# One-time set-up work of a Swin block: from additions inside other steps to planned steps, with a single mask load per table and new priorities

## The edit

Set-up as steps of the plan, one mask load per table, other priorities.

Each piece of set-up work becomes a step of its own, done once (ONCE), with a length, a priority and needs; the first consumers need it through NEEDS and wait on its own semaphore. The weight halves for queries and keys, and those for values, are separate pieces, and so are the halves of fc1, the projection and fc2. The bias products get PSUM tiles of their own. The mask of a table is loaded once, and GpSimd adds the relative bias from that one copy. The tokens of strip 1 are loaded ahead of the tables. Modelled arrivals are later and SETUP nearly empty. Ten of the sixteen AFTER rules are gone, the SPARE rules differ, and all priorities are new.

```diff
-WARM_UPS = (26, 8)
+WARM_UPS = (28, 8)
-TURN_START = (-663191, -441902, -339685, -209086, -86387, 44974, 187202, 413027)
+TURN_START = (-309839, -472304, -340330, -250892, -134173, 25569, 48367, 366283)
 STEPS = {
...
-    "inverse_1": ("pool", 1, 1300, 1148608),
+    "inverse_1": ("pool", 1, 1300, 677123),
-    "project": ("pe", 2, 1700, -2368961), "shortcut": ("pool", 2, 1200, -1829497),
+    "project": ("pe", 2, 1700, -3015243), "shortcut": ("pool", 2, 1200, -1012671),
...
+    "qkv_biases": ("pe", 2, 2700, -3767795), "qkv_biases_out": ("dve", 1, 370, -2246415),
+    "qkv_weights_hi": ("act", 4, 600, -2912910), "qkv_weights_lo": ("dve", 4, 660, -5318852),
+    "sum_tables": ("pool", 1, 3500, -487806), "sum_late_tables": ("pool", 1, 3500, 3206296),
+    "fc1_biases": ("pe", 1, 3000, 386731), "fc1_biases_out": ("dve", 1, 370, -2852721),
+    "fc1_weights_hi": ("act", 2, 880, 1636636), "fc1_weights_lo": ("dve", 2, 960, -117135),
+    "proj_weights_hi": ("act", 1, 550, 82938), "proj_weights_lo": ("dve", 1, 600, 721311),
+    "fc2_weights_hi": ("act", 2, 670, 650237), "fc2_weights_lo": ("dve", 2, 740, 1009585),
 }
-ARRIVAL = {("statistics_1", 0): 4300, ("statistics_1", 1): 12000, ("shortcut", 0): 16000,
-           ("shortcut", 1): 19000, ("shortcut", 2): 21000}
+ARRIVAL = {("statistics_1", 0): 5300, ("statistics_1", 1): 13500, ("shortcut", 0): 21000,
+           ("shortcut", 1): 26000, ("shortcut", 2): 28500, ("qkv_biases", 0): 9900,
+           ("qkv_weights_hi", 0): 9900, ("sum_tables", 0): 14500, ("fc1_biases", 0): 18500,
+           ("fc1_weights_hi", 0): 18500, ("proj_weights_hi", 0): 18500,
+           ("fc2_weights_hi", 0): 23500, ("sum_late_tables", 0): 25000}
-SETUP = {("normalise_1", NPAIR - 1, 0): 1800, ("normalise_1", NPAIR // 2 - 1, 0): 3500,
-         ("inverse_1", 0, 0): 4800, ("normalise_1", NPAIR - 1, 2): 2800,
-         ("to_channels_1", 2, 0): 4000, ("queries_keys_45_hi", 1, 0): 2200, ("scores", 1, 0): 2600,
-         ("biased", 2, 0): 300, ("row_maxima", 1, 0): 2500, ("exponent", 1, 0): 1000,
-         ("projected", 2, 0): 1200}
+SETUP = {("inverse_1", 0, 0): 1300, ("statistics_1", 1, 0): 700, ("to_channels_1", 2, 0): 1300}
 NEEDS = {
...
+    "qkv_biases": lambda s, i: [],
+    "qkv_biases_out": lambda s, i: [("qkv_biases", 1, 0)],
+    "qkv_weights_hi": lambda s, i: [("deviation_1", 0, 0)],
+    "qkv_weights_lo": lambda s, i: [("qkv_weights_hi", i, 0)],
+    "sum_tables": lambda s, i: [], "sum_late_tables": lambda s, i: [],
...
-SPARE = {"qk": 3, "ql": 1, "v": 3, "s": 2, "pt": 1, "o": 2, "pj": 2, "yt": 3, "ny": 3, "f": 3}
+SPARE = {"ql": 3, "v": 2, "s": 3, "o": 2, "pj": 1, "ny": 2, "f": 3, "r": 1, "bq": 3}
...
             sp.dma_start(stage_b[:, 0:OF1], w_b[:, 0:OF1]).then_inc(qkv_in, 16)
+            load_tokens(sp, 1)
             sp.dma_start(rpb_sb[:, :], rpb).then_inc(bias_table_in, 16)
-            for p in range(PH):
-                sp.dma_start(score_bias[:, 0, p, :], mask[:, 0]).then_inc(bias_table_in, 16)
-            load_tokens(sp, 1)
+            sp.dma_start(score_bias[:, 0, 0, :], mask[:, 0]).then_inc(bias_table_in, 16)
...
-            for p in range(PH):
-                sp.dma_start(score_bias[:, 1, p, :], mask[:, 1]).then_inc(late_table_in, 16)
+            sp.dma_start(score_bias[:, 1, 0, :], mask[:, 1]).then_inc(late_table_in, 16)
...
+            def qkv_biases(t, i):
+                if i == 0:
+                    wait_bank("bq", 0, 0)
+                    pe.wait_ge(vec_in, 16)
+                    pe.wait_ge(qkv_in, 32)
+                biases(bank("bq", 0, 0), OQ, range(BF1 // 2 * i, BF1 // 2 * i + BF1 // 2), BETA1,
+                       qkv_bias_full)
...
                 if t == 0 and i == 2:
                     warm_up(WARM_UPS[1])
-                    pe.wait_ge(vec_in, 16)
-                    pe.wait_ge(qkv_in, 32)
-                    biases(bank(*BIAS_TILE)[:, T:], OQ, BF1, BETA1)
-                    pe.wait_ge(qkv_ready, 1)
...
-                if u == 0 and i == 2:
-                    fc2_weights_lo()
...
-            def softmax_biases(kind):
-                pool.wait_ge(bias_table_in, 16 * (PH + 1))
-                if kind:
-                    pool.wait_ge(late_table_in, 16 * PH)
-                for p in range(PH):
-                    table = windows(score_bias[:, kind, p, :])
-                    last = pool.tensor_tensor(table, table, rpb_sb[:, N * p:N * p + N].unsqueeze(1)
+            def softmax_biases(kind, done):
+                for p in reversed(range(PH)):
+                    last = pool.tensor_tensor(windows(score_bias[:, kind, p, :]),
+                                              windows(score_bias[:, kind, 0, :]),
+                                              rpb_sb[:, N * p:N * p + N].unsqueeze(1)
                                               .to_broadcast([128, NW, N]), ALU.add)
-                last.then_inc(bias_table, 1)
+                last.then_inc(done, 1)
```

More of the change, by code:

```diff
@@ new lines @@
+    "statistics_1": ("dve", 4, 520, 1931069), "deviation_1": ("dve", 1, 900, -3688204),
+    "inverse_1": ("pool", 1, 1300, 677123),
+    "normalise_1": ("pool", 4, 970, -600698),
+    "to_channels_1": ("pe", 3, 340, -622919),
+    "normed_hi_1": ("act", 3, 380, -2485385), "normed_lo_1": ("dve", 3, 480, 193839),
+    "queries_keys": ("pe", 2, 1660, -2571740), "queries_keys_45": ("pe", 2, 930, 555864),
+    "queries_keys_hi": ("act", 4, 470, -1816848), "queries_keys_lo": ("dve", 4, 540, 1623554),
@@ new lines @@
+    "queries_keys_45_hi": ("act", 2, 470, -2165960), "queries_keys_45_lo": ("dve", 2, 540, -1596428),
+    "values": ("pe", 2, 1640, 313062), "values_act": ("act", 2, 380, 211161),
+    "values_dve": ("dve", 2, 460, 354019),
+    "scores": ("pe", 6, 640, -657961), "biased": ("dve", 6, 480, 665025),
+    "row_maxima": ("dve", 6, 480, -628087), "subtract_max": ("pool", 6, 800, 1656810),
+    "exponent": ("act", 6, 420, -230315), "row_sums": ("dve", 6, 480, 526216),
+    "inverse_sums": ("dve", 6, 120, -213217), "normalise": ("pool", 6, 800, -1202496),
@@ new lines @@
+    "turn_probs": ("pe", 8, 290, -31724), "probs_first": ("act", 8, 420, -1503958),
+    "probs_second": ("dve", 8, 480, 562516),
+    "attend": ("pe", 8, 500, -800304), "attended_hi": ("act", 2, 940, -170223),
+    "attended_lo": ("dve", 2, 1080, 853305),
+    "project": ("pe", 2, 1700, -3015243), "shortcut": ("pool", 2, 1200, -1012671),
+    "projected": ("dve", 3, 480, -809400),
[4 rows of a table added]
+    "hidden": ("pe", HT, 1660, -1851704), "activate": ("act", 12, 942, -277221),
+    "hidden_lo": ("pool", 12, 890, 457853), "add_fc2_bias": ("pool", 2, 1200, 618063),
@@ L96 @@
            ("normed_lo_2", 0): 960, ("project", 1): 900, ("shortcut", 0): 1500,
-           ("shortcut", 1): 800, ("add_fc2_bias", 0): 1500, ("add_fc2_bias", 1): 800}
+           ("shortcut", 1): 800, ("add_fc2_bias", 0): 1500, ("add_fc2_bias", 1): 800,
+           ("qkv_weights_hi", 2): 330, ("qkv_weights_hi", 3): 330, ("qkv_weights_lo", 2): 370,
+           ("qkv_weights_lo", 3): 370}
 TRANSFERS = {"statistics_1": 3500, "shortcut": 7000}
-ARRIVAL = {("statistics_1", 0): 4300, ("statistics_1", 1): 12000, ("shortcut", 0): 16000,
-           ("shortcut", 1): 19000, ("shortcut", 2): 21000}
@@ L123 @@
     "normed_lo_1": lambda s, i: [("normed_hi_1", i, s)],
-    "queries_keys": lambda s, i: [("normed_lo_1", 2, s), ("scores", 5, s - 1)],
-    "queries_keys_45": lambda s, i: [("normed_lo_1", 2, s), ("scores", 5, s - 1)],
-    "queries_keys_hi": lambda s, i: [("queries_keys", i // 2, s), ("scores", 5, s - 1)],
+    "queries_keys": lambda s, i: [("normed_lo_1", 2, s), ("scores", 5, s - 1)]
+                                 + [("qkv_weights_lo", 1, 0)] * (s == 0),
+    "queries_keys_45": lambda s, i: [("normed_lo_1", 2, s), ("scores", 5, s - 1)]
+                                    + [("qkv_weights_lo", 1, 0)] * (s == 0),
+    "queries_keys_hi": lambda s, i: [("queries_keys", i // 2, s), ("scores", 5, s - 1)]
+                                    + [("qkv_biases_out", 0, 0)] * (s == 0),
     "queries_keys_lo": lambda s, i: [("queries_keys_hi", i, s)],
-    "queries_keys_45_hi": lambda s, i: [("queries_keys_45", i, s), ("scores", 5, s - 1)],
+    "queries_keys_45_hi": lambda s, i: [("queries_keys_45", i, s), ("scores", 5, s - 1)]
+                                       + [("qkv_biases_out", 0, 0)] * (s == 0),
     "queries_keys_45_lo": lambda s, i: [("queries_keys_45_hi", i, s)],
-    "values": lambda s, i: [("normed_lo_1", 2, s), ("attend", 2 * NPAIR - 1, s - 1)],
+    "values": lambda s, i: [("normed_lo_1", 2, s), ("attend", 2 * NPAIR - 1, s - 1)]
+                           + [("qkv_weights_lo", 3, 0)] * (s == 0),
     "values_act": lambda s, i: [("values", i, s), ("attend", 3, s - 1)],
@@ L136 @@
     "biased": lambda s, i: [("scores", i // 2 * 2 + 1, s),
-                            ("exponent", (i - PH) % (2 * PH), s - (i < PH))],
+                            ("exponent", (i - PH) % (2 * PH), s - (i < PH))]
```

(171 more changed lines are left out.)

68 lines of the change are left out of this document (28 added, 40 removed), and 8 rows, old and new, of the table STEPS.

## The program it belongs to

```python
xn = _ln(x, norm1_g, norm1_b)
xs = jnp.roll(xn, (-SHIFT, -SHIFT), axis=(1, 2))          # then cut into windows: xw
q, k, v = split(xw @ qkv_w.T + qkv_b)
attn = jnp.einsum('bnhd,bmhd->bhnm', q * SCALE, k)
attn = softmax(attn + rpb[None] + mask)                    # mask: -100 across the rolled edges
out = jnp.einsum('bhnm,bmhd->bnhd', attn, v) @ proj_w.T + proj_b
x = shortcut + roll_back(out)
h = _ln(x, norm2_g, norm2_b)
h = gelu(h @ fc1_w.T + fc1_b)                              # 192 -> 768
x = x + h @ fc2_w.T + fc2_b                                # 768 -> 192
```

## Baseline

| what | before |
|---|---|
| time, median of 3 runs | 415.99 us (415.85 to 416.7) |
| the profiled execution's own time | 416.07 us |
| span of its slowest core (408.2 to 414.3 us over the cores) | 414.3 us |
| TensorE (PE) busy | 388.7 us, 94% |
| VectorE (DVE), ScalarE (ACT), GpSimd (POOL) busy | 282.2, 269.0, 275.9 us |
| chain that ended last: PE share | 79% |

### One profiled run, no edit

One profiled execution on the slowest core, in us unless ns is written; L12 is line 12 of the kernel. 1 busy time (PEld: TensorE's weight loads), 2 busy tenths in 40 slices (PEclk: granted clock), 3 DMA queues, 4 the chain that ended last, 5 costly groups with the idle time before them and its releaser, 6 DMA issues.

```text
span 414.3 us, 14249 instructions; the slowest of 8 cores (408.2 to 414.3 us)
## 1 busy us (share of the span) xinstructions
PE 388.7 (94%) x5572; PEld 264.1 (64%) x5572; DVE 282.2 (68%) x797; ACT 269.0 (65%) x564; POOL 275.9 (67%) x346
## 2 busy tenths in 40 slices
PE   7794968969899999999999999999999999999996
PEld 3663644847657766686668666766686757666553
DVE  5462577897766898579857984888289927845601
ACT  1521513635697778876888588857976796687490
POOL 7349059445559956996589849974884299557491
PEclk9668859997999999999999999999999999999999
DMA  7960100002000211021101020003000300010001
GB/s 196 293 221 2 58 3 3 5 1 60 2 2 5 60 67 52 5 61 59 62 2 59 18 106 2 5 2 118 2 3 4 119 2 3 3 60 2 23 36 60
DMA packets 5681, 19.08 MB, mean 46 GB/s; under 512 B 766, under 2 KB 2174, under 8 KB 5616
## 3 DMA queue, kind: packets, MB, share of 16 engines
q1 hardware_dynamic: 4544, 13.85, 9.9%
q10 hardware_dynamic: 1072, 4.32, 3.4%
HBM read 13.35 MB, written 4.82 MB: 44 GB/s over the span
## 4 chain that ended last, share of the span: by engine, by line
PE 79%; POOL 5%; DVE 4%; DMA 4%; issue 3%; SPq 2%; ACT 1%; DVEq 0%; ACTq 0%; POOLq 0%
PE ps L590 27%; PE ps L808 17%; PE ps L586 6%; PE ps L752 5%; PE ps L699 5%; DMA xs<-in_x_win 4%; PE ps L598 4%; PE ps L639 4%; PE ps L734 4%; PE ps L489 3%; POOL h_lo L1346 2%; PE ps L628 1%; POOL xs L1338 1%; POOL xtok L1317 1%; PE ps L629 1%
## 5 line engine op out<-in xcount | busy, mean ns | idle before, releaser
L1346 POOL TENSOR_TENSOR h_lo<-gelu,h_hi 128x392 f16<-128x392 f32 x96 | 88.9, 929 | 24.7 <-ACT h_hi L961 23.0
L1362 POOL TENSOR_TENSOR probs<-expd,row_inv 128x392 f32<-128x392 f32 x48 | 39.3, 844 | 40.8 <-DVE row_inv L1224 40.8
L961 ACT ACTIVATE gelu<-ps,bias 128x392 f32<-128x392 f32 x96 | 59.9, 624 | 5.0 <-PE ps L590 4.8
L1338 POOL TENSOR_TENSOR xs<-xs,vec 128x784 f32<-128x784 f32 (+1 forms) x32 | 36.6, 1167 | 37.5 <-DMA xs<-in_x_win 37.5
L961 ACT ACTIVATE h_hi<-ps,bias 128x392 f16<-128x392 f32 x96 | 60.5, 630 | 0.0
L808 PE MATMUL ps<-h_hi,w_hi 128*128 128x392 f16 (+1 forms) x192 | 48.2, 335 | 0.3 <-POOL h_lo L1346 0.3
L808 PE MATMUL ps<-h_hi,w_lo 128*128 128x392 f16 (+1 forms) x192 | 47.5, 329 | 0.0
L808 PE MATMUL ps<-h_lo,w_hi 128*128 128x392 f16 (+1 forms) x192 | 47.5, 329 | 0.0
L1353 POOL TENSOR_TENSOR logits<-logits,row_max 128x392 f32<-128x392 f32 x48 | 39.5, 843 | 7.0 <-DVE row_max L1211 6.8
L1072 DVE BATCH_NORM_STATS2 stats<-ps 98x6 f32<-98x192 f32 x64 | 18.7, 352 | 34.2 <-PE ps L629 34.1
L1287 POOL TENSOR_TENSOR rstd<-var,power_sb 98x4 f32<-98x4 f32 (+1 forms) x25 | 29.8, 1191 | 12.4 <-DVE less L1083 12.4
(11 more groups left out here) (148 smaller groups left out, 1054.4 us busy)
## 6 DMA issues: line engine op xcount, KB each, us to landing
xs<-in_x_win SPq DMA_DIRECT2D x8, 588.0 KB, 3.9
out_dram<-xs SPq DMA_DIRECT2D x7, 588.0 KB, 2.8
xtok<-in_x_tok ACTq DMA_DIRECT2D x6, 588.0 KB
score_bias<-in_mask SPq DMA_DIRECT2D x6, 196.0 KB, 12.6
xtok<-in_x_tok SPq DMA_DIRECT2D x1, 588.0 KB
out_dram<-xs SPq DMA_DIRECT2D x3, 196.0 KB, 1.9
stage<-in_w_fc SPq DMA_DIRECT2D x1, 576.0 KB, 16.7
stage_a<-in_w_a SPq DMA_DIRECT2D x1, 480.0 KB, 10.3
```

Source lines behind the costliest of these rows:

```text
L961: act.activation(tile, bank("f", i, m)[:, 0:T], ACT.Gelu, bias=bias[:, BF1 + j:BF1 + j + 1], scale=1.0 / W_SCALE).then_inc(done, 1)
L1338: return pool.tensor_tensor(x1, x1, vec[:, col:col + 1].unsqueeze(2).to_broadcast(list(x1.shape)), ALU.add)
L1346: pool.tensor_tensor(h_lo[par][:, j, :], gelu[:, i % HT, :], h_hi[par][:, j, :], ALU.subtract).then_inc(low_done, 1)
L1362: pool.tensor_tensor(probs[:, par, p].rearrange("p g b n -> p (g b) n")[:, :, 0:N], expd[:, n % PH, :].rearrange("p (w n) -> p w n", n=N), ...
```

## A guess before measuring

The prediction took TensorE as full from 120 to 320 us, with gains only in the first 93 us: 4 + 0.5 + 2 = 6.5 us, nearly all kept, giving 409.5 us, range 403.5 to 415.5.

## Timing with the edit

Change in run time: +4.5%.

| what | before | after |
|---|---|---|
| time, median | 416.0 us | 435.24 us (433.44 to 436.11) |
| ratio to before, 95% interval | | 1.0453 (1.0416 to 1.0491) |
| span of the profiled core | 414.3 us | 431.6 us |
| PE busy | 388.7 us | 395.4 us |
| filler matmuls put in by the plan (line 489 before, 525 after) | 82, 16.9 us | 137, 25.7 us |

The account below looks back on a forecast made before the run.

Parts of the forecast that it names:

- The middle: From 120 to 320 us TensorE is busy 199.17 of 200 us, so new priorities win almost nothing and can only lose.
- the gain of the start: In the first 93 us, where fixed orders make TensorE wait: 6.5 us won, nearly all kept.
- the sum: Gains expected in the first 93 us: 4 + 0.5 + 2 = 6.5 us.
- The way to the other side: Every strip: TensorE waits for hidden layer's low halves, 1.2 us in each of eight, 9.6 us; about 419 us; slower 0.11.
- Strip 1's inverse moves to its statistics: GpSimd's inverse, 33.50 us before, starts near 25.3 us; normalising ends near 31.2, 8 us earlier; 4 us counted.
- its hole: TensorE is busy only 4.62 us between 30 and 40 us; at most 5.4 us idle can be used, 4 counted.
- About 6.5 us won in the start: First 93 us: strip 1, bias products and weight halves together win 6.5 us, nearly all kept as TensorE is full afterwards.
- the 0.5 us for bias products ahead of strip 0's transposes: Start of TensorE's work: moving bias products ahead of strip 0's transposes shifts their length, about 0.5 us won.
- The 2 us for the weight halves: Before 93 us: weight halves leave VectorE's chain; one visible piece is 0.75 us, with the others 2 us counted.
- The mask's 784 KB: Loads at the start: four mask loads of 196 KB fall away, 3.1 us at 249 GB/s, bringing shortcut tiles forward; nothing added.
- The missing AFTER rules: Every strip: with the new orders they may leave TensorE waiting for the low halves, 9.6 us in all.

## Looking back

### Why the prediction was wrong, point by point

The main cause first: **the new fixed order of the steps, with the PSUM banks and filler matmuls that go with it, makes the kernel slower, and not the set-up work.** With the whole change in place but the old order of steps, banks and fillers, the kernel took 418.06 us, a ratio to before of 1.0025 (0.9987 to 1.0062); with the old set-up and the new orders it took 437.42 us (one execution), against 416.0 before and 435.24 after. The time follows the order in both.

- *The middle: TensorE is full from 120 to 320 us, so the new priorities can win almost nothing there and can only lose; the gain of the start is kept.* The first half was right, and the loss is what happened; the step that failed is that no loss was put into the sum. Strips that came every 42.9 us before (once 43.9) come every 44.9 to 47.8 us after. From strip 2 to strip 6 the change lost 13.9 us. With the old order put back behind the first 125 us of the plan, the strips return to 42.9 us and the kernel takes 424.63 us: 10.6 of the 19.2 us come back. That run shows the cost of the middle.
- *The way to the other side* was named as TensorE waiting in every strip, 1.2 us in each of eight, for the low halves of the hidden layer. The kind was right. The size was about 3.5 us a strip in four strips, and the wait was another: PE waited before the score, attention, LayerNorm, query and turning matmuls, none of them more than 0.9 us a strip on average on the profiled core, and not for the low halves (0.3 us in the whole kernel). A single suspect, the table change of ScalarE that the new order moves into the middle of the attention, was taken away by leaving the GELU out, and the kernel still took 435.0 us. Which exchange of steps makes the strip longer stays open: the orders of the four engines belong together, and no smaller part of the middle was exchanged on the chip.
- *Strip 1's inverse moves to its statistics, 8 us earlier, and TensorE fills 4 us of its hole with strip 1.* This failed. The inverse began at 31.82 us instead of 33.50, since VectorE finished the statistics at 31.74 instead of 25.27 us; the prediction held VectorE's order fixed while it moved GpSimd's. The normalised strip was ready 1.6 us earlier, at 37.74 us, and then TensorE, whose order had values, bias products, more queries and keys and 31 filler matmuls first, took it up at 47.14 us, 7.6 us later than before. The hole was filled all the same (PE busy 10.00 instead of 4.62 us between 30 and 40 us), but with strip 0's work and set-up. Nor did strip 1's late start cost the time: with only the first 35 us of the plan new, its inverse began at 32.78 us, and it still reached the second LayerNorm at 119.8 us instead of 124.2.
- *About 6.5 us won in the start, nearly all kept.* A lead did arise but was not kept: with each matmul on real data weighed by its spacing at full clock, TensorE was about 5 us ahead at 109 us of the kernel before, and about 3 us behind at 141 us (an estimate from the two traces). Where only the first 35 us of the plan were new and the rest old, the mean span over all cores was 3 us shorter (409.6 against 412.6 us), but the time of the slowest core, which the metric takes, shows no gain: ratio 0.9986 (0.995 to 1.0021). So the forecast gain (1.6%) isn't in the time even with a good middle behind it. Of its smaller terms, the 0.5 us for bias products ahead of strip 0's transposes had the wrong sign where it can be read: strip 0's queries and keys began at 26.62 instead of 21.65 us. The 2 us for the weight halves can't be read off by themselves.
- *The mask's 784 KB bring the shortcut tiles forward; nothing is added.* Right: GpSimd takes up the tiles of strips 1 and 2 from 23.57 instead of 28.95 us, and with the changed loads and the old order the inverse began 3.7 us earlier, at 29.79 us, without a change in time.
- *The missing AFTER rules* were thought a risk. They do nothing: with them or without, the plan puts out the same order.

The Trainium skill, "Trainium Architecture — The Big Picture", section "Inside one NeuronCore", says that each engine runs its own instruction stream and that the engines meet only through semaphores. The trace agrees: TensorE ran its 31 fillers for 5.87 us although the strip behind them had been ready since 37.74 us.

### What to carry to other kernels

Where a change touches the priorities of a list scheduler, it can replace the order of the whole kernel, as here, and a stage that is full can then only get worse: price that stage first, not the holes of the start. If the schedule is computed by the kernel itself, compare its own modelled ends and strip lengths ahead of anything else; here they pointed the right way (418.3 against 395.1 us) although no modelled time was exact. And judge progress by the work of all strips together, and not by the mark of one: here strip 0 came 5.5 us earlier and strip 1 6.6 us later, and neither number told when the lead of the start was lost.

### What the runs showed of the hardware that was not expected

Fifteen table loads of ScalarE, 1.28 us each and 19.2 us in all, could be taken away with little or no gain: 435.0 us, ratio to before 1.0409 (1.0326 to 1.0493), against 435.24 us and 1.0453. Their lines held 1% of the chain that ended last, some 4 us; the interval is too wide to say whether these came back, but the 19.2 us of ScalarE did not.
